# Slots 1, 2 and 8 to 10 reordered, the split of W2 moved, the low part of the packed weight formed by TensorE in its bank, and the norms handed on piece by piece

### Which function is being tuned?

```python
x = L0_attn_x                                     # (2, 2048, 1024) float32
x = x + attn(layernorm(x))                        # 4 layers of width 128 between Win (1024->128) and Wout (128->1024)
x = x + ffn(layernorm(x))                         # 1024 -> 1024, weight unpacked from 4 bits
# attn: h = x Win^T + bin; for each of 4 layers:
#   h = h + sconv(silu(layernorm(h))) * scl       # first-order complex recurrence along the length
#   h = h + silu(layernorm(h) W1^T + b1) W2^T + b2        # 128 -> 512 -> 128
# then layernorm(h) Wout^T + bout
# ffn weight: w[o, i] = (nibble - 8) * scales[o] + w_ortho[o, i]
```

### Which lines change?

The low part of the packed weight is formed in the bank: behind the transpose, TensorE multiplies the high part by minus the identity and adds it to the bank, and ScalarE evicts the rest; VectorE's subtraction is gone. The dequantised weight has two buffers in turn. Weight block 0 is handled in slot 2 instead of slot 1, the other blocks' transposes come after the mixer's transposes to tokens. The middle's normalised tile has a buffer of its own and is no longer kept in z. Each of the first three normalised pieces of a layer norm raises a semaphore of its own, and TensorE waits piece by piece; the variance is written before the negated mean. The product with Win is made of whole pairs of tiles or, for tiles 10 to 17, tile by tile. In slot 10 the statistics of the mixer come ahead of the low part of x, and the first half of the back product starts with the passes that need only the high part. W2's split goes ahead of the MLP on ScalarE and behind the mixer on VectorE.

```diff
--- before.py
+++ after.py
@@ -75,8 +75,20 @@
     def win_of(n):
-        done = fronts_of(n - 1) if n > 1 else []
-        return done[-1] // 2 if done and done[-1] % 2 == 1 else None
+        done = fronts_of(n - 1) if n >= BACK else []
+        return done[-1] - win_tiles(done[-1]) + 1 if done and done[-1] % 2 == 1 else None
+
+    def win_behind(n):
+
+        return fronts_of(n)[0] if 0 < n < MID else None
+
+    def win_tiles(f):
+
+        return 1 if TILES_PER_CHUNK + 2 <= f < TILES_PER_CHUNK + BACK else 2
+
+    def win_key(f):
+
+        return ("Win", f if win_tiles(f) == 1 else f - f % 2)
     def middle_of(n):
...
@@ -252,7 +264,10 @@
         ff = sb("ff", [P, 2, CHUNK])
         ff_rest = nc.alloc_sbuf_tensor_at("ff_rest", [P, 2, CHUNK], f32r, offset=at)
         ff_hi = sb("ff_hi", [P, 2, CHUNK], f32r)
+        at = nc.sbuf_base
         W2_hi = sb("W2_hi", [P, LAYERS, FT, P], f32r)
+        deq_odd = nc.alloc_sbuf_tensor_at("deq_odd", [P, V], fp32, offset=at)
+        minus_ident = nc.alloc_sbuf_tensor_at("minus_ident", [P, P], f32r, offset=at + 4 * V)
         bn = sb("bn", [P, 3, R, 3])
...
@@ -274,12 +289,12 @@
         Wout_nat = normed[:, :, :, :].rearrange("p a r d -> p (a r) d")
         w_nat = [xr[:, 0, :], xr[:, 1, :]]
         nibbles_in = [xr[:, 2, i * HALF:(i + 1) * HALF].bitcast(i32) for i in range(2)]
-        offsets = xr[:, 3, :].bitcast(i32).rearrange("p (i two) -> p i two", two=2)
-        w_deq = xr[:, 3, :]
+        w_deq = [xr[:, 3, :], deq_odd[:, :]]
+        offsets = [d.bitcast(i32).rearrange("p (i two) -> p i two", two=2) for d in w_deq]
...
-        xhat = z[:, :, :].rearrange("p a t -> p (a t)")
+        xhat = sb("xhat", [P, V])[:, :]
...
@@ -556,12 +575,18 @@
                     square(lev)
                 if m is not None:
                     root(0, m)
+                if n == 2:
+                    add_ortho(0)
+                    for q in after(fronts_of(1)[1]):
+                        root_w(0, q)
                 if w is not None and w > 0:
                     add_ortho(w)
...
@@ -603,16 +624,16 @@
                 act.wait_ge(shift_ready[i], q + 1)
                 lane = lane_freed(act, i, q, n)
                 for r in range(R):
-                    last = nc.scalar.activation(normed[:, lane, r, :], bank[b][:, r * P:(r + 1) * P], ACT.Identity,
-                                                bias=shift[:, i, r:r + 1], scale=rstd[:, i, r:r + 1])
-                last.then_inc(drained[b], 1)
+                    nc.scalar.activation(normed[:, lane, r, :], bank[b][:, r * P:(r + 1) * P], ACT.Identity,
+                                         bias=shift[:, i, r:r + 1], scale=rstd[:, i, r:r + 1]).then_inc(
+                        normed_ready[i] if r < R - 1 else drained[b], 1)
             def front_out(f, u):
...
+                                         bank[b][:, :], ACT.Copy).then_inc(x_hi_ready, 1)
+
+            def weight_low_out(w):
+
+                for u in range(2):
+                    b, k = TURN["weight", w, u]
+                    act.wait_ge(w_lo_ready, 2 * w + u + 1)
+                    nc.scalar.activation(w_lo[:, u * KH:(u + 1) * KH, w * P:(w + 1) * P],
+                                         bank[b][:, :].rearrange("p (k o) -> p k o", k=KH),
+                                         ACT.Copy).then_inc(drained[b], 1)
+
+            def weight_out(w):
+
+                for u in range(2):
+                    b, k = TURN["weight", w, u]
+                    act.wait_ge(filled[b], k + 1)
+                    nc.scalar.activation(w_hi[:, u * KH:(u + 1) * KH, w * P:(w + 1) * P],
+                                         bank[b][:, :].rearrange("p (k o) -> p k o", k=KH),
+                                         ACT.Copy).then_inc(w_hi_ready, 1)
             for n in SLOTS:
...
+                if mid is not None and not filling(n):
+                    norm_middle(mid)
+                if n == BACK:
+                    act.wait_ge(w_ready, OT)
+                if n in CONVERT:
+                    for i in range(LAYERS):
+                        b, k = TURN["prep", "W2", i]
+                        act.wait_ge(drained[b], k + 1)
+                    nc.scalar.activation(W2_hi[:, CONVERT[n], :, :], W2T[:, CONVERT[n], :, :],
+                                         ACT.Copy).then_inc(W2_hi_ready, 1)
+                if (c is None or not split_ff(c)) and win_of(n) is not None:
                     win_out(win_of(n))
...
@@ -754,44 +823,27 @@
                             win_out(win_of(n))
                         if j in (1, 2) and fr:
                             front_out(fr[0], j - 1)
+                        if n == 2 and j == 1:
+                            weight_out(0)
+                if mid is not None and filling(n):
+                    norm_middle(mid)
                 if g is not None and filling(n):
                     normalise(2, g, n)
-                if mid is not None:
-                    if m is not None:
-                        act.wait_ge(mixed, m + 1)
-                    if mid > 0:
-                        bw, kw = TURN["middle", mid - 1, 1]
-                        act.wait_ge(filled[bw], kw + 1)
-                    norm_w(1, mid, xhat, xr[:, mid % 4, :])
+                if n == MID:
+                    middle_out(mid)
                 if n > 0:
                     for f in fr[:1]:
                         norm_ahead(f)
                     for f in fr[1:]:
                         front_out(f, 0)
                         front_out(f, 1)
-                        norm_ahead(f)
-                if mid is not None:
-                    for u in range(2):
-                        b, k = TURN["middle", mid, u]
-                        act.wait_ge(filled[b], k + 1)
-                        if mid >= 2 and u == 0:
-                            bw, kw = TURN["back", mid - 2, 1]
-                            act.wait_ge(filled[bw], kw + 1)
-                        nc.scalar.activation(x_hi[:, mid % 2, u * KH:(u + 1) * KH, :].rearrange("p k t -> p (k t)"),
-                                             bank[b][:, :], ACT.Copy).then_inc(x_hi_ready, 1)
-                if w is not None:
-                    for u in range(2):
-                        b, k = TURN["weight", w, u]
-                        act.wait_ge(filled[b], k + 1)
-                        nc.scalar.activation(w_hi[:, u * KH:(u + 1) * KH, w * P:(w + 1) * P],
-                                             bank[b][:, :].rearrange("p (k o) -> p k o", k=KH),
-                                             ACT.Copy).then_inc(w_hi_ready, 1)
-                if n in CONVERT:
-                    for i in range(LAYERS):
-                        b, k = TURN["prep", "W2", i]
-                        act.wait_ge(drained[b], k + 1)
-                    nc.scalar.activation(W2_hi[:, CONVERT[n], :, :], W2T[:, CONVERT[n], :, :],
-                                         ACT.Copy).then_inc(W2_hi_ready, 1)
+                if mid is not None and n > MID:
+                    middle_out(mid)
+                if w is not None and w > 0:
+                    weight_low_out(w - 1)
+                    weight_out(w)
+                if w == OT - 1:
+                    weight_low_out(w)
                 if g is not None:
                     b, k = TURN["final features", g]
...
@@ -914,15 +966,18 @@
             def stats(i, q):
                 b, k = TURN[TOKENS[i], q]
-                dve.wait_ge(filled[b], k + 1)
+                if q > 0:
+                    dve.wait_ge(rstd_ready[i], q)
                 for r in range(0, R, 2):
+                    if r == 0:
+                        dve.wait_ge(filled[b], k + 1)
                     pair = bank[b][:, r * P:(r + 2) * P].rearrange("p (two d) -> p d two", two=2)
                     step(vv.bn_stats(bn[:, i, r:r + 2, :].rearrange("p two c -> p (two c)"), pair))
                 settle()
                 if q > 0:
                     dve.wait_ge(shift_ready[i], q)
-                vv.tensor_scalar(negmean[:, i, :], bn[:, i, :, 1], -1.0, None, ALU.mult)
                 vv.tensor_scalar(var[:, i, :], bn[:, i, :, 2], 1.0 / P, EPS, ALU.mult, ALU.add).then_inc(var_ready[i], 1)
+                vv.tensor_scalar(negmean[:, i, :], bn[:, i, :, 1], -1.0, None, ALU.mult).then_inc(mean_ready[i], 1)
             def residual(key, u, t):
...
@@ -977,33 +1037,28 @@
                 vv.tensor_tensor(W2_rest[:, l, :, :], W2T[:, l, :, :], W2_hi[:, l, :, :].bitcast(fp32),
                                  ALU.subtract).then_inc(W2_lo_ready, 1)
-            def weight_lo(before):
-                for u in range(2):
-                    b, k = TURN["weight", before, u]
-                    dve.wait_ge(w_hi_ready, 2 * before + u + 1)
...
@@ -1087,10 +1139,6 @@
                     if 0 < l and m < STAGES_PER_CHUNK and st == 0:
                         dve.wait_ge(table_step, TABLE_STEPS * (LEVELS - SHARED_LEVELS) * l)
```

(112 more changed lines are left out.)

108 lines of the change are left out of this document (67 added, 41 removed).

### What did one profiled run look like?

One profiled execution on the slowest core, in us unless ns is written; L12 is line 12 of the kernel. 1 busy time (PEld: TensorE's weight loads), 2 busy tenths in 40 slices (PEclk: granted clock), 3 DMA queues, 4 the chain that ended last, 5 costly groups with the idle time before them and its releaser, 6 DMA issues.

```text
span 889.0 us, 12129 instructions
## 1 busy us (share of the span) xinstructions
PE 814.8 (92%) x3914; PEld 649.0 (73%) x3914; DVE 672.8 (76%) x1357; ACT 486.3 (55%) x862; POOL 370.0 (42%) x534
## 2 busy tenths in 40 slices
PE   5587777787999999999999999999999999999998
PEld 4465556555778787877888888887777777888886
DVE  6678988988689797979787887878888886543441
ACT  5466666676465566667565656656555555512211
POOL 3887876564344343535244442432222223112210
PEclk9788898897999999999999999999999999999999
DMA  8222221221021122202222211111111111121211
GB/s 285 72 77 101 84 94 61 106 67 53 24 72 48 71 73 71 72 24 72 72 72 72 71 48 48 49 48 48 48 48 48 48 48 48 48 95 66 78 72 47
DMA packets 18708, 61.11 MB, mean 69 GB/s; under 512 B 1939, under 2 KB 3030, under 8 KB 18646
## 3 DMA queue, kind: packets, MB, share of 16 engines
q1 hardware_dynamic: 18596, 60.32, 19.4%
q10 hardware_dynamic: 50, 0.01, 0.0%
HBM read 43.55 MB, written 16.78 MB: 68 GB/s over the span
## 4 chain that ended last, share of the span: by engine, by line
PE 62%; DVE 17%; issue 8%; ACT 7%; POOL 5%; DMA 0%; DVEq 0%; ACTq 0%; POOLq 0%
PE bank L1194 12%; PE bank L1196 12%; PE bank L1195 12%; PE bank L1241 4%; PE bank L1188 4%; PE bank L1181 3%; PE bank L1174 3%; ACT normed L606 2%; PE bank L1313 2%; PE bank L1314 2%; DVE z L1102 2%; PE bank L1319 2%; DVE bn_w L905 2%; DVE xr L932 2%; PE bank L1359 2%
## 5 line engine op out<-in xcount | busy, mean ns | idle before, releaser
L1194 PE MATMUL bank<-w_hi,x_hi 128*128 128x512 f32 x512 | 211.1, 412 | 0.0
L1196 PE MATMUL bank<-w_hi,x_lo 128*128 128x512 f32 x512 | 202.9, 396 | 0.0
L1195 PE MATMUL bank<-w_lo,x_hi 128*128 128x512 f32 x512 | 202.2, 395 | 0.0
L463 POOL TENSOR_TENSOR rstd<-var,minus_half 128x4 f32<-128x4 f32 x72 | 77.2, 1073 | 190.9 <-DVE var L925 190.8
L932 DVE TENSOR_TENSOR xr<-bank,xr 128x512 f32<-128x512 f32 x128 | 86.5, 690 | 80.7 <-PE bank L1196 80.5
L446 POOL TENSOR_TENSOR rstd_w<-var_w,minus_half 128x1 f32<-128x1 f32 x64 | 49.5, 773 | 213.3 <-DVE var_w L912 211.9
L606 ACT ACTIVATE normed<-bank,shift,rstd 128x128 f32<-128x128 f32 x288 | 107.6, 466 | 29.9 <-POOL shift L465 29.2
L1196 PEld LDWEIGHTS bank<-w_hi,x_lo 128*128 128x128 f32 x512 | 96.5, 188 | 23.5
L1195 PEld LDWEIGHTS bank<-w_lo,x_hi 128*128 128x128 f32 x512 | 96.9, 189 | 19.8
L749 ACT ACTIVATE ff_hi<-bank,par 128x512 fp32r<-128x512 f32 x88 | 60.8, 691 | 91.6 <-PE bank L1319 90.5
L1194 PEld LDWEIGHTS bank<-w_hi,x_hi 128*128 128x128 f32 x512 | 96.5, 188 | 19.5
(11 more groups left out here) (149 smaller groups left out, 1603.9 us busy)
## 6 DMA issues: line engine op xcount, KB each, us to landing
xr<-in_L_attn_x_dram SPq DMA_DIRECT2D x36, 512.0 KB, 4.2
out_dram<-xr SPq DMA_DIRECT2D x32, 512.0 KB, 2.9
xin<-in_L_attn_x_dram SPq DMA_DIRECT2D x26, 512.0 KB, 3.2
xr<-in_L_ffn_w_ortho_dram SPq DMA_DIRECT2D x8, 512.0 KB, 3.5
xr<-n_L_ffn_base_packed_dram SPq DMA_DIRECT2D x8, 256.0 KB, 3.8
xr<-in_L_attn_W_dram SPq DMA_DIRECT2D x1, 1024.0 KB, 5.2
z<-in_L_attn_Win_dram SPq DMA_DIRECT2D x1, 512.0 KB, 7.5
normed<-in_L_attn_Wout_dram SPq DMA_DIRECT2D x1, 512.0 KB, 6.2
```

What stands on the lines that cost most here:

```text
L463: nc.gpsimd.tensor_tensor(rstd[:, i, :], var[:, i, :], minus_half[:, :], ALU.pow).then_inc(rstd_ready[i], 1)
L1194: mm(ps, hi, w_h, start=first, stop=False)
L1195: mm(ps, hi, w_l, start=False, stop=False)
L1196: return mm(ps, lo, w_h, start=False, stop=last)
```

### How fast was the old version?

| | before |
|---|---|
| time of the profiled execution | 890.78 us, span 889.0 us |
| busy: TensorE, VectorE, ScalarE, GpSimd | 814.8, 672.8, 486.3, 370.0 us |
| TensorE, one product 128x128 by 128x512 of two split parts (L1194) | 412 ns |
| TensorE, one 128x128 transpose of a normalised piece (L1181) | 294 ns |
| TensorE, 8 transposes of a full-width tile at full clock, then 4 of the mixer's tokens (chain of waits at 146.85 us) | 0.87 us, then 0.45 us |
| ScalarE, one eviction of 128x512 (L751) | 689 ns |
| ScalarE, one normalised piece of 128x128 (L606) | 466 ns |

### Did it help?

The kernel needs nearly the same time, 0.43% less.

The changed kernel took 884.85 us, the median of 7 runs (883.72 to 886.2), against 888.15 us before, measured beside it. The ratio is 0.9957, 95% interval 0.9942 to 0.9973: faster by 0.43%, about 3.3 to 4 us. Forecast were 876 us and a range of 867 to 886.

The account below looks back on a forecast made before the run. The fill was taken as bound by hand-overs, the work behind it by TensorE. Gains summed to 18 us, less 6 for TensorE's and ScalarE's added work: 888 - 12 = 876 us, 8 times in 10 between 867 and 886.

Parts of the forecast that it names:

- The steady part: Work behind the fill, bound by TensorE (350.9 of 357 us busy): same number of products, so its time should stay.
- The weight's low part: In the fill, 16 subtractions (10.3 us) leave VectorE: 4 us counted as gain, 6 taken back for TensorE's and ScalarE's added work.
- the fill: Where layers run before the back half has begun: slots of 17 us, said to be bound by hand-overs.
- The way to the other side: ScalarE's evictions precede the next normalisation: seven slots grow 0.6 us each, ending near 892 us; slower overall given 0.09.
- Pieces of the norm handed on: In the fill, three of four transposes run under TensorE's wait for normalised pieces: up to 13 us over 15 turns, 4 counted.
- The weight's transposes moved back: In six slots of the fill they go behind transposes the next statistics wait for: 5 us, of which 3 counted.
- slot 2's wait for GpSimd: The wait of 4.2 us for GpSimd's addition in slot 2 mostly goes: 3 us.
- the variance first: Variance written ahead of the mean in the norms: about 0.2 us a turn, counted as 2 us.
- Slots 9 and 10: Middle no longer shares z and the first half's products start before the low part of x: may give 2 us.

### Why the prediction missed

The kernel was forecast to get faster by 12 us, to 876, and got faster by 3 to 4. The direction was right. The largest single cause of the measured outcome is one that the forecast did not look at. On ScalarE the norm of the middle tile was put ahead of the MLP's evictions from slot 10 on. There it waits 2.67 us a slot for its shift from GpSimd and is still running when TensorE has filled the bank for the first eviction; that eviction starts 0.64 us later, and TensorE gets the operand made from it (ff_rest) late. With that norm alone put back behind the evictions the kernel took 876.7 us instead of 884.9: 8.2 us. The second cause is the new way of forming the weight's low part, which cost 5.8 us: with VectorE's subtraction back the kernel took 879.1 us.

Where the time went is told below by mixer stages: a stage ends where VectorE starts its last addition to h, and stage n lies in slot n. In the profiled executions the time to the end of stage 10 fell by 3.5 us, where the forecast had its 12, and behind it by 1.1 us, where it had nothing. That this is near nothing is luck: it is a gain of 6.1 us in stages 10 to 17 and a loss of 5.0 us behind them. It is luck as well that the kernel with the norm put back lands on the forecast's 876.

Point by point:

- "The steady part gets neither more nor fewer products and should stay." This step failed. The number of products says nothing of where they wait. From stage 17 to 31 the time grew by 4.7 us, with slots of 22.43 instead of 21.82 us, by the place of the norm. From stage 9 to 17 it fell by 8.4 us, of which W2's split (ScalarE's copy of the high part of an MLP weight, and VectorE's difference to it) is the larger part: with the split at its old place that stretch grew by 5.2 us and the kernel by 4.9. There it waited 1.4 us for ScalarE and took 2.1 us instead of 0.7 while GpSimd's addition of the bias ran. The forecast took a part where TensorE is busy 350.9 of 357 us as closed. It held 6 us of idle time, and it could grow.
- The weight's low part moved from VectorE (10.3 us of it) to TensorE and ScalarE. It was sized as a gain of 4 us and a cost of 6. This step failed too. The cost was named but is larger: with VectorE's subtraction back the kernel was 5.8 us faster, 4.2 of them at the turn from slot 8 to 9, where ScalarE stands 1.80 us for TensorE's product. The gain did not show at all, as VectorE did not set the fill's time. In six slots of the fill its 7.7 us of subtractions became 6.7 us more of waiting for ScalarE's high part of the normalised tokens (3.5 to 10.2 us); with 1.3 us more on it in each slot, the time from stage 1 to 8 became 1.3 us shorter. The way to the other side that the forecast named, evictions ahead of the next normalisation, was the right mechanism. It struck in one slot with 3 to 4 us and not in seven with 0.6.
- Pieces of the norm handed on: counted as 4 us, measured as 0.9 with the hand-on alone taken out, which is not clear of noise. The wait that the sum rested on, 26.6 us, did fall to 6.7, but the transposes themselves no longer overlap (45.2 to 55.9 us busy). Of the four transposes of a turn the first three are hidden, yet the turn still ends one transpose behind the last piece, and from stage 1 to 8 the kernel took 118.2 us with and 117.0 us without the hand-on. It earned 2.0 us from stage 9 to 31, where nothing was counted.
- The weight's transposes moved back, slot 2's wait for GpSimd, the variance first: counted as 3, 3 and 2 us. Stages 1 to 8 became 6.9 us shorter in all, which is near that sum, but not for its reasons alone. Slot 2's wait of 4.2 us went, and the slot is 4.4 us shorter; the next one is 4.3 us longer, so from stage 1 to 3 the time is 37.1 us before and 37.0 after. In slot 2 a subtraction on VectorE also took 2.84 us instead of 0.69 beside the second of GpSimd's two additions there. Slot 8 is 3.9 us shorter, and in it VectorE's two scans took 4.58 us before, with GpSimd's addition of the bias beside them, and 2.45 us after: a hold-up that the forecast did not look at. No run parts these from each other, so how they share the 6.9 us is open. The weight's eight transposes, written as 1.7 us, take 0.87 us in the trace of the kernel before; the sum used 0.9.
- Slots 9 and 10, counted as 2 us. From stage 9 to 10 the time fell from 20.3 to 17.9 us, 2.4 us. The turn before it, from stage 8 to 9, grew by 3.9 us; with block 7's low part alone back on VectorE 3.1 us of it went, with all eight blocks' 4.2.
- Slot 1 was not in the sum. From stage 0 to 1 the kernel before took 23.8 us, the changed one 26.4. But the end of stage 1 lies at 73.3 us before, and at 73.2 to 73.3 us in four kernels that share the changed one's code up to there; only in the changed kernel and the one with the norm put back does it lie at 75.1 and 74.6 us, with a granted clock of 0.86 from 50 to 74 us instead of 1.00. So up to there the changed code lost nothing where the clock was the same, and 1.4 to 1.9 us in two executions go with where the lower clock fell.

With both losses undone the kernel took 870.45 us, 18.2 us below the kernel before it. That is more than the forecast, and not for the forecast's reasons alone: the 8.4 us of stages 9 to 17 were not in it, but for the 2 us of slot 10.

### What carries over to other kernels?

Moving an instruction earlier on an engine with a fixed order moves its wait earlier too. Before doing so, look at the time at which its last operand comes, add its own length (here GpSimd's shift at 681.0 us and 1.24 us), and compare with the time at which the next instruction's operand is ready (here about 681.6): what sticks out is lost. An engine with slack in its sum is no free place for work: ask at which point of its order the new instruction stands, above all at a turn where another stage starts, and compare one event per slot in both traces, since gains and losses of several us can cancel in the total. Work taken off an engine that waits for another can come back as a longer wait. A wait that disappears from the list of waits is not a gain until the slot is shorter; look whether the busy time of the group grew by the same amount, or the next slot by the same time.

### What did the runs show of the hardware?

- The same subtraction of 128x512 on VectorE, both inputs in SBUF, took 2.14 us where an addition of 128x1024 ran on GpSimd beside it and 0.69 us where GpSimd had only a sum of one column (the split of W2 at its old and at its new place); that small sum took 0.64 us there instead of 0.19. In five places the subtraction ended 0.54 to 0.56 us behind the end of GpSimd's addition, wherever it had started. Subtractions with one input in a PSUM bank kept their 1.28 to 1.29 us for two beside such an addition.
- TensorE's transposes that are fed piece by piece count as more busy time without being slower: the same 288 transposes, 0.27 us each in the median, are 45.2 us with one wait ahead of four, as the four overlap, and 55.9 us with a wait ahead of each. The busy time of the engine is 823.9 against 832.4 us in spans of 883.6 and 884.4. A busy share cannot be compared between such kernels.
- The granted clock in slots 3, 5 and 7 was 0.80 before and is 0.90 to 1.00 after, in slot 6 it was 1.00 and is 0.90, at slots of nearly the same length (from stage 2 to 8 17.2 us a slot before, 16.8 after). At 1.00 the products of 128x512 columns start 0.22 to 0.24 us apart, at the lower level, 1.2 GHz, 0.42 to 0.43 us. By the Trainium skill, "TensorE: Matmul & The Clock Gate", section "Back-to-back issue gap", the gap of an isolated product of this width is 216 ns at 2.4 GHz and 427 ns at 1.2 GHz; the trace agrees at the lower level and lies about a tenth above it at full clock. For a stream of weight loads and products the same section states about 131 ns; these products run in such a stream and stay at 0.22 us or more, so here the measurement decides. That the better clock brought little because the slots of the fill end on hand-overs was not tested.
- One stretch at the lower clock falls into 40 to 50 us in some executions (0.53 granted, then 1.00 up to 74 us) and partly into 50 to 74 us in others (0.83, then 0.86). With the same code the turn from stage 0 to 1 took 24.9 us in the first case and 26.4 us in the second. The runs of one kernel lie from 0.7 to 5.4 us apart, so single executions are no measure of a change of 2 us.
